# Cross attention after two deformable convolutions: keys and queries read from one image, values moved behind them

**Trace summary.** How to read it: one execution, slowest core, us unless ns; L and a number is a source line. 1 busy time by engine, 2 the same in 40 slices (tenths; PEclk the granted TensorE clock), 3 DMA queues, 4 the chain that set the end, 5 groups by cost and what they waited for, 6 DMA issues and landing times.

```text
span 116.8 us, 4540 instructions; the slowest of 8 cores (113.7 to 116.8 us)
## 1 busy us (share of the span) xinstructions
PE 95.5 (82%) x1981; PEld 69.1 (59%) x1981; DVE 65.1 (56%) x181; ACT 56.0 (48%) x131; POOL 11.5 (10%) x24
## 2 busy tenths in 40 slices
PE   5979899999789899999974964499998979979400
PEld 2554367667664476777632542498897856667300
DVE  6433768764774787556796072480586284356700
ACT  4424799982537798743201022883333833435300
POOL 8421000000003000000000000000600050300200
PEclk9999999999999999999998599557999999999955
DMA  3996334311121111000000000000000000000010
GB/s 63 189 258 183 65 37 54 72 41 35 40 67 39 39 37 36 6 6 6 0 0 0 3 0 6 0 0 0 0 6 0 0 6 0 0 6 0 6 29 33
DMA packets 5598, 3.98 MB, mean 34 GB/s; under 512 B 2531, under 2 KB 5062, under 8 KB 5576
## 3 DMA queue, kind: packets, MB, share of 16 engines
q1 hardware_dynamic: 5432, 3.65, 14.0%
q10 hardware_dynamic: 144, 0.01, 0.1%
HBM read 3.51 MB, written 0.15 MB: 31 GB/s over the span
## 4 chain that ended last, share of the span: by engine, by line
PE 62%; DVE 16%; DMA 5%; ACT 5%; issue 4%; ACTq 1%; POOL 1%; SPq 1%; DVEq 0%; POOLq 0%
PE psum L994 13%; PE psum L928 11%; PE psum L944 6%; DMA wdcn_sb<-wdcn 5%; PE psum L1005 4%; PE psum L979 4%; PE psum L1165 4%; PE psum L955 3%; PE psum L1217 2%; PE psum L1183 2%; PE psum L1026 1%; PE psum L1307 1%; DVE es L836 1%; PE psum L1169 1%; DVE st L834 1%
## 5 line engine op out<-in xcount | busy, mean ns | idle before, releaser
L928 PE MATMUL psum<-zero 128*128 128x128 f16 x305 | 24.3, 230 | 0.2 <-issue 0.2
L928 PEld LDWEIGHTS psum<-zero 128*128 128x128 f16 x305 | 19.7, 104 | 4.4 <-issue 2.4
L994 PE MATMUL psum<-prod,zt 30*64 30x42 f32 (+13 forms) x720 | 16.4, 225 | 0.4 <-issue 0.2
L994 PEld LDWEIGHTS psum<-prod,zt 30*64 30x64 f32 x720 | 13.7, 131 | 2.5 <-issue 0.5
L638 DVE TENSOR_TENSOR prod<-vm,ax 128x450 f32<-128x450 f32 (+1 forms) x18 | 9.6, 534 | 2.4 <-ACT ax L457 2.3
L944 PE MATMUL psum<-img,w_sb 128*64 128x288 f32 x48 | 7.9, 492 | 2.3 <-DVE img L774 2.3
L457 ACT ACTIVATE ax<-ax 128x450 f32<-128x450 f32 (+1 forms) x18 | 9.2, 510 | 0.6
L454 ACT ACTIVATE ax<-psum 128x450 f32<-128x450 f32 (+1 forms) x18 | 8.5, 473 | 1.5 <-PE psum L979 1.5
L414 POOL TENSOR_TENSOR kt<-kraw,rblk_sb 128x576 f32<-128x576 f32 (+1 forms) x2 | 3.0, 1522 | 50.2 <-ACT kraw L546 50.2
L607 DVE TENSOR_SCALAR vy<-ay 128x240 f32<-128x240 f32 (+1 forms) x18 | 4.9, 272 | 5.5 <-ACT ay L448 5.1
L944 PEld LDWEIGHTS psum<-img,w_sb 128*64 128x64 f32 x48 | 3.9, 163 | 6.3 <-DVE img L774 2.8
(11 more groups left out here) (208 smaller groups left out, 157.1 us busy)
## 6 DMA issues: line engine op xcount, KB each, us to landing
pick_sb<-pick SPq DMA_DIRECT2D x10, 96.0 KB, 2.2
wdcn_sb<-wdcn SPq DMA_DIRECT2D x2, 288.0 KB, 6.4
w_sb<-w SPq DMA_DIRECT2D x2, 192.0 KB, 5.0
img<-ximg SPq DMA_DIRECT2D x1, 340.0 KB, 3.4
selp_sb<-selp SPq DMA_DIRECT2D x1, 320.0 KB
woff_sb<-woff SPq DMA_DIRECT2D x2, 96.0 KB, 2.2
out<-result SPq DMA_DIRECT2D x1, 144.0 KB
wk_sb<-wk SPq DMA_DIRECT2D x1, 128.0 KB, 3.5
```

The costliest lines, as they stand in the source:

```text
L928: last = mm(tile[:, SPARE:512], zero16[:, 0:128], zero16[:, SPARE:512], start=False, stop=True, skip_group_check=True)
L994: last = mm(at(sums[s], (r0 - sums_start(l, s)) * W + ca, [(W, r1 - r0), (1, cb - ca)]), zt[own, cx, k], at(prod[k % 2][own, :], (r0 - fir ...
```

**Starting point.**

- time, median of 3 runs (lowest to highest): 118.56 us (118.15 to 120.4)
- the profiled execution's own time / its span on the slowest core (core 5): 118.84 us / 116.8 us
- spans of the 8 cores: 113.7 to 116.8 us
- PE busy / DVE / ACT / POOL (core 5): 95.5 / 65.1 / 56.0 / 11.5 us
- share of the chain that ended last: PE / DVE / DMA / ACT: 62% / 16% / 5% / 5%
- mean granted TensorE clock, cores 0 to 7: 0.93 to 0.97 of full

**Task.**

```python
def cross_attention(x, wq, bq, wk, bk, wv, bv, gamma):
    q = conv1x1(x, wq, bq); k = conv1x1(x, wk, bk); v = conv1x1(x, wv, bv)
    e_h = jnp.einsum('bchw,bckw->bhwk', q, k)       # along a column, diagonal masked
    e_w = jnp.einsum('bchw,bchv->bhwv', q, k)       # along a row
    att = jax.nn.softmax(jnp.concatenate([e_h, e_w], axis=3), axis=3)
    out_h = jnp.einsum('bckw,bhwk->bchw', v, att[..., :h_])
    out_w = jnp.einsum('bchv,bhwv->bchw', v, att[..., h_:])
    return gamma * (out_h + out_w) + x
cross = lambda t: cross_attention(t, cr_wq, cr_bq, cr_wk, cr_bk, cr_wv, cr_bv, gamma)
return cross(cross(channel_weighted(x, ...)) + cross(spatial_weighted(x, ...)))
```

**Modification.** Keys and queries of the columns no longer read `xcols` but `xt`, with a step of 24 elements (96 bytes) between neighbours; column values still read `xcols`. On TensorE keys and queries come first, row values behind them, and column values behind the "e" and "p" energies; the fillers ahead of the sums go from 30 to 4 and from 16 to 6. ACT copies row values after the keys, and column values after its part of the log sums, ahead of the probabilities. The ring's order follows.

```diff
@@ -150,7 +150,7 @@
 FIRST = ("woff0", "params")
 SPARE = 384
 
-FILL = {"zs0": 12, "zs1": 12, "first0": 8, "first1": 8, "ready0": 12, "ready1": 12, "tap0": 1, "tap1": 2, "start": 12, "x1": 36, "x2": 47, "x3": 18, "input0": 26, "sums0": 30, "split0": 18, "exp0": 4, "input1": 4, "sums1": 16, "split1": 18,
+FILL = {"zs0": 12, "zs1": 12, "first0": 8, "first1": 8, "ready0": 12, "ready1": 12, "tap0": 1, "tap1": 2, "start": 12, "x1": 36, "x2": 47, "x3": 18, "input0": 26, "sums0": 4, "split0": 18, "exp0": 4, "input1": 4, "sums1": 6, "split1": 18,
         "exp1": 12}
 SECOND = ("selp", "selx", "grid")
 NEXT = ("woff1", "wdcn1", "xrel1")
@@ -256,12 +256,12 @@
         items = [(("u",), 1, sem("u_copied"), 1), (("logits",), 1, sem("logits_exp"), 1), (("spare",), 0, sem("logits_exp"), 1),
                  (("scale",), 1, sem("scale_exp"), 1)]
         for x in range(2):
-            items += [(("v", x, 0, s), 1, sem("v_copied"), 4 * x + s + 1) for s in range(2)]
             items.append((("k", x), 1, sem("k_copied"), x + 1))
             items += [(("q", x, h), 1, sem("q_copied"), 2 * x + h + 1) for h in halves(x)]
-            items += [(("v", x, 1, s), 1, sem("v_copied"), 4 * x + 2 + s + 1) for s in range(2)]
+            items += [(("v", x, 0, s), 1, sem("v_copied"), 4 * x + s + 1) for s in range(2)]
             items += [(("e", x, h), 1, sem("e_shifted"), 2 * x + h + 1) for h in halves(x)]
             items += [(("p", x, 0, d, s), 1, sem("p_turned"), 8 * x + 2 * d + s + 1) for d in range(2) for s in range(2)]
+            items += [(("v", x, 1, s), 1, sem("v_copied"), 4 * x + 2 + s + 1) for s in range(2)]
             items.append((("lse", x), 1, sem("lse_turned"), x + 1))
             items += [(("d", x, h), 1, sem("gap_cut"), 2 * x + h + 1) for h in halves(x)]
             items += [(("p", x, 1, d, s), 1, sem("p_turned"), 4 + 2 * d + s + 1) for h in halves(x)[1:] for d in range(2) for s in range(2)]
@@ -538,14 +538,13 @@
 
                     nc.scalar.activation(xcols[0][0:C].rearrange("p (w h) -> p w h", h=H), grid3(x3[0:C]).rearrange("p h w -> p w h"),
                                          ACT.Copy, scale=small[0:C, SR:SR + 1]).then_inc(sem("att_columns"), 1)
-                values_copy(x, 0)
                 att.wait_full(act, ("k", x))
                 if x:
                     act.wait_ge(sem("k_rows"), x)
                     act.wait_ge(sem("k_spread"), x)
                 nc.scalar.activation(kraw[:, 0:n * W], att.tile(("k", x))[:, 0:n * W],
                                      ACT.Identity, bias=const["bk"][:, 0:1]).then_inc(sem("k_copied"), 1)
-                values_copy(x, 1)
+                values_copy(x, 0)
                 for h in halves(x):
                     mine = es[:, 3 * h:3 * h + 3]
                     act.wait_ge(sem("e_shifted"), 2 * x + h + 1)
@@ -555,6 +554,7 @@
 
                 att.wait_full(act, ("lse", x))
                 nc.scalar.copy(t3[0:32, :], att.tile(("lse", x))[0:32, 0:GP]).then_inc(sem("lse_split"), 1)
+                values_copy(x, 1)
                 probabilities(x, 0)
 
                 mine = share[:, 0:HALF * len(halves(x))]
@@ -1171,12 +1171,16 @@
                         if g == 2:
                             last.then_inc(att.full_sem(item), 1)
 
+            def in_order(x, d, half_image):
+
+                return xt[x][:, half_image * HALF:(half_image + 1) * HALF] if d == 0 else at(xt[x][:], half_image * HR, [(1, HR), (W, H)])
+
             def keys(x):
                 item, n = ("k", x), groups(x)
                 att.wait_free(pe, item)
                 for r in range(G):
                     for d in range(2):
-                        rows = (xt[x], xcols[x])[d][:].rearrange("p (g r n) -> p g r n", r=G, n=W)[:, :, r, :]
+                        rows = at(xt[x][:], r * W, [(G * W, NG), (1, W)]) if d == 0 else at(xt[x][:], r, [(G, NG), (W, H)])
                         strips = [(64 * d, 64 * d + 64, slice(0, 64), rows)] if x == 0 else [
                             (64 * d + 32 * s, 64 * d + 32 * s + 32, slice(32 * s, 32 * s + 32), rows[:, n * s:n * s + n]) for s in range(2)]
                         for a0, a1, columns, mine in strips:
@@ -1188,14 +1192,13 @@
                 item = ("q", x, h)
                 att.wait_free(pe, item)
                 for d in range(2):
-                    view = (xt[x], xcols[x])[d]
                     if x == 0:
-                        last = mm(att.tile(item)[64 * d:64 * d + 64, 0:HALF], const["wq"][:], view[:, h * HALF:(h + 1) * HALF],
+                        last = mm(att.tile(item)[64 * d:64 * d + 64, 0:HALF], const["wq"][:], in_order(x, d, h),
                                   start=True, stop=True, skip_group_check=True)
                     else:
                         for s in range(2):
                             last = mm(att.tile(item)[64 * d + 32 * s:64 * d + 32 * s + 32, 0:HALF], const["wq"][:, 32 * s:32 * s + 32],
-                                      view[:, s * HALF:(s + 1) * HALF], start=True, stop=True, skip_group_check=True)
+                                      in_order(x, d, s), start=True, stop=True, skip_group_check=True)
                 last.then_inc(att.full_sem(item), 1)
 
             def energies(x, h, strips=STRIPS):
@@ -1254,15 +1257,13 @@
                 last.then_inc(att.full_sem(item), 1)
 
             for x in range(2):
-                busy_until(f"input{x}", ("v", x, 0, 0))
+                busy_until(f"input{x}", ("k", x))
                 w("att_input", 2 * x + 1)
                 w("channels_weighed", 1)
-                values(x, 0)
-                w("att_columns", 2 * x + 2)
                 keys(x)
                 for h in halves(x):
                     queries(x, h)
-                values(x, 1)
+                values(x, 0)
                 w("k_spread", x + 1)
                 for h in halves(x):
                     item = ("e", x, h)
@@ -1277,6 +1278,8 @@
                     last.then_inc(att.full_sem(item), 1)
                 w("k_rows", x + 1)
                 energies(x, 0)
+                w("att_columns", 2 * x + 2)
+                values(x, 1)
                 busy_until(f"sums{x}", ("lse", x))
                 item = ("lse", x)
                 w("lse", x + 1)
```

**Predicted.** The prediction took the chain of waits through TensorE, then the softmax sums on VectorE and ScalarE, as the bound: 118.56 - 1.48 - 0.72 + 0.16 = 116.5 us, range 115.4 to 118.6.

**Outcome.** The edit cost 2.3% of the run time.

| | before | after |
|---|---|---|
| time, median of 4 runs (lowest to highest) | 119.48 us (118.15 to 121.1) | 122.65 us (120.66 to 124.59) |
| ratio, 95% interval | | 1.0226 (1.0144 to 1.0307) |
| the profiled execution's time / span of its slowest core | 118.84 / 116.8 us (core 5) | 120.66 / 118.6 us (core 1) |
| PE / DVE / ACT busy | 95.5 / 65.1 / 56.0 us | 96.9 / 65.4 / 55.8 us |

A forecast was written before the change was run, and what follows sets the result against it.

The forecast's parts named there:

- I hold full speed for the likelier: Keys and queries of both attention passes: TensorE reads fp32 columns 96 bytes apart at full pace, so nothing is added.
- The rival: Keys and queries: strided fp32 stream takes twice as long, giving 119.7 us; no own chance, slower by over 2% 0.09.
- column values moved off the chain in pass 0: Attention pass x=0: first energies start where the column values started, 1.48 us earlier.
- keys that start earlier in pass 1: Attention pass x=1: keys start where the row values started, 0.72 us earlier.
- a wait from the ring: Pass x=0: second probability energies wait for the fourth exponential of the first half, not the third; 0.16 us given back.
- their 2.61 us: Pass x=0: row values still stand ahead of the energies and keep 2.61 us, covering the copies of keys and queries.
- The rest of that step: Pass x=0: column values land in 1.85 us of fillers; ScalarE's two late copies fit into 1.28 us of idle time.

**Why the prediction was wrong.**

I forecast 116.5 us in a range of 115.4 to 118.6, most likely a small gain. The changed kernel took 122.65 us (median, against 119.48 us before beside it), 2.3% more by the ratio.

- **The main cause is the 96-byte step, and the step of the prediction that failed is "I hold full speed for the likelier": the sum put nothing for the strided read.** Column keys and queries read the row-order image with 24 elements between neighbours. A matmul of 288 such fp32 columns holds its part of TensorE for 0.71 us, where 288 adjacent ones take 0.24 us. Keys and queries grew from 2.10 to 5.79 us in pass 0 and from 1.13 to 3.00 us in pass 1, all on the chain of waits. With the step set to 1 element and nothing else changed the kernel took 0.984 of the time before (0.973 to 0.996); with the step alone put into the old order it took 1.038 (1.027 to 1.049). The product of the two is 1.021, and the change as a whole measured 1.023.
- **The rival was named, but priced too low and left outside the range.** I took a doubling of the strided stream as its worst, 119.7 us, while the range ended at 118.6; keys and queries took 2.7 times as long in both passes. No row of the kernel before showed TensorE reading at such a step, and I took the pace of its fp32 matmuls for a sign of spare room. With the step at 1, 2, 4, 8 and 24 elements keys and queries of pass 1 took 1.22, 1.34, 2.28, 2.30 and 3.00 us. The Trainium skill says in "SBUF — State Buffer", in the table of specifications, that full bandwidth needs at least two hits per 16-byte line. By that rule the change was to be expected to cost something, as each fp32 column lies on a line of its own. The runs agree on where it begins, between 8 and 16 bytes.
- **The new order gained less than reckoned, and the total came out near the forecast in part by luck.** I reckoned 1.48 us for column values moved off the chain in pass 0 and 0.72 us for keys that start earlier in pass 1, less 0.16 us for a wait from the ring, which makes 116.5 us, a ratio of 0.983 to 118.56 us; with the step set to 1 element the ratio was 0.984. The pieces are smaller. On a core whose clock was at half when the attention began, the first energies came 5.12 us after the fillers in place of 6.19 us, 1.07 us less and not 1.48 (on a core nearly at full clock 3.63 us in place of 4.92, 1.29 us less). Those of pass 1 came after 2.12 us in place of 2.77, 0.65 us less. With the ring's wait that makes 1.3 us where the sum had 2.04; the rest of what the profiled cores differed by is mostly an attention that happened to begin 0.45 us earlier.
- **Row values do not keep their 2.61 us.** I said that they stay at that length. It came from the granted clock, which was 0.50 from 74 to 80 us on the profiled core of the kernel before. Behind keys and queries the row values found the full clock and took 1.48 us. This softened the loss: from that core to the profiled one of the changed kernel, which also began at half clock, pass 0 lost 1.08 us up to its first energies, while core 4, nearly at full clock in both kernels by then, went from 4.92 us (77.49 to 82.41) to 7.22 us (75.30 to 82.52), a loss of 2.30 us. The device time follows the slowest core, and in both profiles that was one on which the half clock lasted past 79 us.
- **The wait from the ring was mis-sized.** In the new order the second probability energies of pass 0 wait for the PSUM bank that the fourth exponential reads, and I gave that 0.16 us. It cost 0.41 us: TensorE started 0.25 us after that exponential had ended, and I had counted the end alone. With the step set to 1 the stretch from the first to the second energies was 7.43 us, against 7.03 before, so this belongs to the order and not to the step. The rest of that step held: the fourth exponential ended 7.19 us after the first energies in both kernels, so the moved column values and their copies on ScalarE made this stretch no longer.
- **Keeping the column image does not give the order's gain.** With the new order and column keys and queries read from the column image again the kernel took 1.004 of the time before (0.998 to 1.010). The keys then wait about 0.9 and 0.7 us for that image. The strided read bought off about 1.6 us of waiting with 3.69 us more for keys and queries in pass 0 and 1.87 us more in pass 1.

**What to carry to other kernels.**

A moving operand of TensorE (the one whose columns are streamed through) read at a step is not free because the product is the same: here fp32 columns 16 or 32 bytes apart doubled the time of the matmuls and 96 bytes made it nearly three times as long, while 8 bytes apart cost little. Before a transposed copy is dropped in favour of a strided read, compare the wait for the copy with the extra time of every matmul that would read at the step. When no row shows an operation that the sum hangs on, the range has to hold at least the unfavourable case that one has priced oneself; here even that case, a doubling, was too low.

**What the runs showed of the hardware.**

- Pace of one moving stream, fp32, in the changed kernel, from the last four query matmuls of pass 1 (two strips side by side, each 576 columns one behind the other): 1.43 us at 96 bytes (2.5 ns a column), 1.03 us at 32 and 1.02 us at 16 bytes (1.8 ns). At 4 bytes all eight query matmuls together, four strips side by side, took 0.50 us (0.9 ns). The Trainium skill, in "SBUF — State Buffer", table of specifications, counts by 16-byte lines; the jump between 8 and 16 bytes agrees with that, while the further rise from 32 to 96 bytes is a measurement of these runs, with its cause open.
- The pace at 96 bytes did not follow TensorE's clock. Keys and queries of pass 0 took 5.79 us on core 1, its first 1.8 us at a granted clock of 0.50, 5.74 us on core 4, nearly all at 1.00, and 5.81 us on core 6, all at 1.00. At a step of 1 element they took 3.64 us on core 3, at 0.50 from 77 to 80 us, and 2.15 us on core 0 (77.21 to 79.36), nearly all at 1.00. The chain of the kernel after on core 4, then on core 6:

```profile
75.30 1.77 PE psum L1187 x10
...
81.04 1.48 PE psum L1165 x12
```

```profile
75.00 1.84 PE psum L1187 x10
...
80.81 1.48 PE psum L1165 x12
```

The windows of the kernel after, core 1 and then core 4 (stretch, us, busy us of PE, PEld, DVE, ACT, POOL with counts, granted clock, DMA share, GB/s):

```profile
77.00:79.00 2.00, 2.00 (x17) 1.83 (x16) 1.06 (x2) 0.98 (x1) 0.00 (x0) 0.50 0.00 0
79.00:81.00 2.00, 2.00 (x12) 1.10 (x9) 0.39 (x1) 0.38 (x1) 0.34 (x1) 0.84 0.00 0
```

```profile
77.00:79.00 2.00, 2.00 (x10) 0.83 (x7) 0.36 (x1) 0.38 (x1) 0.32 (x1) 1.00 0.00 0
79.00:81.00 2.00, 2.00 (x4) 0.20 (x2) 0.91 (x2) 0.00 (x0) 1.67 (x1) 1.00 0.00 0
```

- Streams at a 96-byte step still ran beside one another: in pass 1 the two strips of the column direction kept the pace per strip (1.43 us for two matmuls of 288 columns each), the same 0.71 us a matmul that the single strip of pass 0 took.
